# Attention's operand parts through DRAM: one store and 24 loads for twelve stores and four loads

### What is the reference?

```python
def proj(W, b):
    return (hidden_states @ W.T + b).reshape(B, S, H, HD).transpose(0, 2, 1, 3)
q = proj(Wq, bq)
k = proj(Wk, bk)
v = proj(Wv, bv)
...
attn1 = jnp.einsum('bhqd,bhkd->bhqk', q, k)
attn2 = jnp.einsum('bhqd,qkd->bhqk', q, rk2)
attn = jax.nn.softmax((attn1 + attn2) / scale, axis=-1)
w1 = jnp.einsum('bhqk,bhkd->bhqd', attn, v)
w2 = jnp.einsum('bhqk,qkd->bhqd', attn, rv2)
x = (w1 + w2).transpose(0, 2, 1, 3).reshape(B, S, E)
out = x @ Wo.T + bo
```

### What does the change do?

- The parts of a sequence are written to DRAM once, in one transfer of 128 rows; what was repeated by the twelve stores is now read several times, in 24 loads of 8 partitions each. Eight of the loads are issued at each of three steps (from 7 in layers 0 and 2, from 8 in layer 3).
- In layer 3 the store stands at step 7 instead of 6 (behind the store of numerators of that step), and the projection of queries and keys at step 0 instead of 2, that of the values at step 2 instead of 3.
- In layers 2 and 3 the matmuls that add `bv` to the values are gone. Once in each layer `bv @ wo` is computed by a matmul, copied by ScalarE and added to `bo` by VectorE; the output projection adds this row instead of `bo`.

```diff
...
         self.operands = self.keep[:, :, :].rearrange("p t d -> p (t d)").bitcast(BF16)\
             .rearrange("p (w j g n) -> p w j g n", w=2, j=2, g=GROUPS)
-        self.parts_dram = nc.dram_tensor("parts", [2, 2 * len(Q_PARTS) * P * SEQ], BF16).ap()
+        self.parts_dram = nc.dram_tensor("parts", [2, P * PARTS * 2 * SEQ], BF16).ap()
         self.bank = [ctx.enter_context(nc.psum_tensor(f"bank{i}", [P, 512], F32)) for i in range(8)]
         self.scratch = self.sb("scratch", [P, SCRATCH])
         self.used = 0
...
     pe.matmul(to[:, SEQ:2 * SEQ], wk, xk, start=True, stop=True).then_inc(A.proj_full, 1)
-def project_v(pe, A, to, x, wv, bias=None):
+def project_v(pe, A, to, x, wv):
     for kt in range(QT):
-        if bias is not None:
-            pe.matmul(to[:, kt * P:(kt + 1) * P], bias[0], bias[1], start=True, stop=False)
-        ins = pe.matmul(to[:, kt * P:(kt + 1) * P], x[:, kt * P:(kt + 1) * P], wv, start=(bias is None), stop=True)
+        ins = pe.matmul(to[:, kt * P:(kt + 1) * P], x[:, kt * P:(kt + 1) * P], wv, start=True, stop=True)
     ins.then_inc(A.proj_full, 1)
...
     LAG_SHIFT, LAG_TURN, LAG_EXP, LAG_VALUES, LAG_TAKE, LAG_BACK, LAG_DIVIDE, LAG_JOIN, LAG_OUT, LAG_ADD = \
         1, 2, 3, 4, 5, 6, 7, 8, 9, 10
-    STORES, LOADS = 2 * len(Q_PARTS), 2 * 2
-
-    def __init__(self, nc, m, name, weights_ready, raw, lead, fills_at=0, split_at=5, load_at=7, v_taken=2, pad=0, cols=VCOLS, ring=Z_RING):
+    LOADS = 2 * len(Q_PARTS) * 2
+
+    def __init__(self, nc, m, name, weights_ready, raw, lead, fills_at=range(9), split_at=5, load_at=7, v_taken=2, pad=0, cols=VCOLS, ring=Z_RING):
         self.nc, self.m, self.name, self.lead = nc, m, name, lead
         self.weights_ready, self.v_taken = weights_ready, v_taken
         self.pad, self.cols, self.fills_at = pad, cols, fills_at
...
         self.set, self.set_count = sem("set"), 3
         self.parts_stored, self.operands_ready = sem("parts_stored"), sem("operands_ready")
         self.sp_fence = sem("sp_fence")
+        self.bias = m.carve(P)[0:1, :]
+        self.bias_full, self.bias_set, self.bias_ready = sem("bias_full"), sem("bias_set"), sem("bias_ready")
     def sequences(self, eng, one):
         one(0, 0, True, False)
...
     def fill_at(self, step, thunks):
         for n, thunk in enumerate(thunks):
-            if step == self.fills_at + n:
+            if step == self.fills_at[n]:
                 thunk()
     def taken(self, b, n):
...
         def splits(b):
             pool.wait_ge(self.proj_free, self.taken(b, self.v_taken - 1))
-            pool.wait_ge(self.parts_stored, 16 * self.STORES * (b + 1))
+            pool.wait_ge(self.parts_stored, 16 * (b + 1))
             copy(self.parts[0], self.f).then_inc(self.qk_chain, 1)
             pool.wait_ge(self.qk_chain, PARTS * b + 1)
             pool.tensor_tensor(self.left_over, self.f, self.parts[0], ALU.subtract).then_inc(self.qk_chain, 1)
...
             if not second:
                 sp.wait_ge(self.operands_ready, 16 * self.LOADS * (b - 1))
                 sp.sem_inc(self.sp_fence, 1)
-            rows = m.parts_dram[j:j + 1, :].rearrange("o (w h n d q) -> (o h) d w n q", w=2, h=HEADS, n=len(Q_PARTS), d=HD)
-            for which, parts in enumerate((Q_PARTS, K_PARTS)):
-                for place, part in enumerate(parts):
-                    sp.dma_start(rows[:, :, which, place, :], self.split[:, part, which * SEQ:(which + 1) * SEQ])\
-                        .then_inc(self.parts_stored, 16)
-
-        def load_operands(b, j, second):
-            sp.wait_ge(self.parts_stored, 16 * self.STORES * (b + 2))
-            sp.sem_inc(self.sp_fence, 1)
-            if not second:
-                sp.wait_ge(self.sc_full, UNITS * (b - 1))
+            sp.dma_start(m.parts_dram[j:j + 1, :].rearrange("o (p c) -> (o p) c", p=P),
+                         self.split.rearrange("p n c -> p (n c)")).then_inc(self.parts_stored, 16)
+
+        def load_operands(b, j, second, places):
+
+            if 0 in places:
+                sp.wait_ge(self.parts_stored, 16 * (b + 2))
                 sp.sem_inc(self.sp_fence, 1)
-            frm = m.parts_dram[j:j + 1, :].rearrange("o (w g f r q) -> o w f r g q", w=2, g=GROUPS, f=2, r=DEPTH)
-            for which in range(2):
-                for f in range(2):
-                    sp.dma_start(self.qk[HALF * f:HALF * f + DEPTH, which, j, :, :], frm[0, which, f])\
-                        .then_inc(self.operands_ready, 16)
+                if not second:
+                    sp.wait_ge(self.sc_full, UNITS * (b - 1))
+                    sp.sem_inc(self.sp_fence, 1)
+            frm = m.parts_dram[j:j + 1, :].rearrange("o (g f d n w q) -> o g f d n w q", g=GROUPS, f=2, d=HD, n=PARTS, w=2)
+            for place in places:
+                for which, parts in enumerate((Q_PARTS, K_PARTS)):
+                    for f in range(2):
+                        row = HALF * f + HD * place
+                        sp.dma_start(self.qk[row:row + HD, which, j, :, :], frm[0, :, f, :, parts[place], which, :]
+                                     .rearrange("g d q -> d g q")).then_inc(self.operands_ready, 16)
         def one(b, j, first, last):
             for step in range(UNITS):
...
                     at_step(b, step, first, last)
                 if step == self.split_at and not last:
                     store_parts(b + 1, 1 - j, first)
-                if step == self.load_at and not last:
-                    load_operands(b + 1, 1 - j, first)
-
-        sp.sem_inc(self.parts_stored, 16 * self.STORES)
+                if self.load_at <= step < self.load_at + len(Q_PARTS) // 2 and not last:
+                    load_operands(b + 1, 1 - j, first, range(2 * (step - self.load_at), 2 * (step - self.load_at) + 2))
+
+        sp.sem_inc(self.parts_stored, 16)
         store_parts(0, 0, True)
-        load_operands(0, 0, True)
+        load_operands(0, 0, True, range(len(Q_PARTS)))
         if begin is not None:
             begin()
         self.sequences(sp, one)
+
+    def bias_row(self, pe, bv, wo):
+
+        pe.matmul(self.b_out[0:1, 0:P], bv, wo, start=True, stop=True).then_inc(self.bias_full, 1)
+        pe.wait_ge(self.bias_ready, 1)
+
+    def take_bias_row(self, act):
+        act.wait_ge(self.bias_full, 1)
+        act.activation(self.bias, self.b_out[0:1, 0:P], ACT.Copy).then_inc(self.bias_set, 1)
+
+    def add_bias(self, dve, bo):
+        dve.wait_ge(self.bias_set, 1)
+        dve.tensor_tensor(self.bias, self.bias, bo, ALU.add).then_inc(self.bias_ready, 1)
     def f_free(self, eng, b):
...
                     ins.then_inc(A.proj_full, 1)
                 return [first, global_part, query_part, window,
-                        lambda: project_v(pe, A, bank(), x, w["a2_wv"][:, :], (w["ones"][:, :], w["a2_bv"][:, :]))]
-
-            A.tensor(pe, project, w["a2_wo"][:, :], bias=(w["ones"][:, :], w["a2_bo"][:, :]))
+                        lambda: project_v(pe, A, bank(), x, w["a2_wv"][:, :])]
+
+            pe.wait_ge(*weights_ready)
+            A.bias_row(pe, w["a2_bv"][:, :], w["a2_wo"][:, :])
+            A.tensor(pe, project, w["a2_wo"][:, :], bias=(w["ones"][:, :], A.bias))
         @block.scalar
         def _(act):
...
                                          scale=width[:, j, qt, u:u + 1], bias=offset[:, j, qt, u:u + 1])
                 ins.then_inc(square_ready, 1)
+            A.take_bias_row(act)
             A.scalar(act, take_projections, 1.0, before)
         @block.vector
...
                                          ALU.mult).then_inc(window_ready, 1)
                 link.close()
+            A.add_bias(dve, w["a2_bo"][:, :])
             A.vector(dve, weigh, window, shift=(0, 1))
...
 def layer3_attention(nc, m, w, weights_ready, keys_dram, values_dram, outside, rel, rden, tail):
-    A = Heads(nc, m, "a3", weights_ready, 2, lead=1, fills_at=2, split_at=6, load_at=8, pad=OUTER,
+    A = Heads(nc, m, "a3", weights_ready, 2, lead=1, fills_at=(0, 2), split_at=7, load_at=8, pad=OUTER,
               cols=VCOLS + QT * BLOCKS, ring=2 * Z_RING)
     A.sc_free, A.sc_credit = A.z_ready, A.ring
     A.set_count += 2 + 2 * QT
...
                     pe.wait_ge(A.xb_ready, b + 1)
                     project_qk(pe, A, to, w["a3_wq"], w["a3_wk"], x, x)
-                return [first, lambda: project_v(pe, A, bank(), x, w["a3_wv"], (w["ones"][:, :], w["a3_bv"]))]
-
-            A.tensor(pe, project, w["a3_wo"], bias=(w["ones"][:, :], w["a3_bo"]))
+                return [first, lambda: project_v(pe, A, bank(), x, w["a3_wv"])]
+
+            pe.wait_ge(*weights_ready)
+            A.bias_row(pe, w["a3_bv"], w["a3_wo"])
+            A.tensor(pe, project, w["a3_wo"], bias=(w["ones"][:, :], A.bias))
         @block.scalar
         def _(act):
...
                 return [take_qk, lambda: take_v_heads(act, A, b, j, bank())]
+            A.take_bias_row(act)
             A.scalar(act, take_projections, 1.0, shift=(1,))
         @block.vector
```

(5 more changed lines are left out.)

### What does the profiler show before the change?

One profiled execution on the slowest core, in us unless ns is written; L12 is line 12 of the kernel. 1 busy time (PEld: TensorE's weight loads), 2 busy tenths in 40 slices (PEclk: granted clock), 3 DMA queues, 4 the chain that ended last, 5 costly groups with the idle time before them and its releaser, 6 DMA issues. The chain is left out here.

```text
span 4094.6 us, 67726 instructions
## 1 busy us (share of the span) xinstructions
PE 3322.1 (81%) x19041; PEld 2107.6 (51%) x19041; DVE 1950.6 (48%) x7537; ACT 1893.6 (46%) x3871; POOL 480.5 (12%) x638
## 2 busy tenths in 40 slices
PE   3888844669996888886999999777787865579998
PEld 1444432336664555443777777544444444447776
DVE  3888955454445767764111111335555654441111
ACT  2888822332224888873434444334445542233332
POOL 0111101100000111100000000024444520000000
PEclk9899955679996888885999999888778876689999
DMA  4222200000001222210000000166677752200000
GB/s 158 53 61 53 55 1 0 0 0 0 0 0 44 47 47 47 48 30 0 1 0 0 0 0 0 43 239 147 148 159 154 161 124 58 61 19 0 0 0 20
DMA packets 325229, 202.61 MB, mean 49 GB/s; under 512 B 94450, under 2 KB 314724, under 8 KB 324220
## 3 DMA queue, kind: packets, MB, share of 16 engines
q1 hardware_dynamic: 312828, 182.52, 17.9%
q0 software_dynamic: 12288, 18.89, 2.7%
HBM read 88.34 MB, written 112.98 MB: 49 GB/s over the span
## 5 line engine op out<-in xcount | busy, mean ns | idle before, releaser
L1714 PEld LDWEIGHTS bank<-arena,scratch 128*128 128x128 f32 x6144 | 717.5, 192 | 95.7 <-issue 95.7
L1761 DVE SCALAR_TENSOR_TENSOR x<-bank,cw,x 128x128 f32 x896 | 252.3, 344 | 993.3 <-PE bank L1714 993.3
L1714 PE MATMUL bank<-arena,scratch 128*128 128x128 f32 x6144 | 718.3, 275 | 0.0
L1706 PE MATMUL bank<-xnT,arena 128*128 x1536 | 708.4, 596 | 11.7 <-ACTq L1730 11.7
L432 PE MATMUL bank<-ident,scratch 128*128 128x128 f32 x3072 | 557.0, 310 | 105.9 <-ACT scratch L518 34.6
L518 ACT ACTIVATE scratch<-bank 128x512 f32<-128x512 f32 x768 | 458.0, 597 | 162.5 <-PE bank L432 161.8
L432 PEld LDWEIGHTS bank<-ident,scratch 128*128 128x128 f32 x3072 | 361.7, 154 | 303.3 <-issue 171.8
L421 PE MATMUL bank<-keep 48*128 48x256 bf16 x1536 | 325.6, 297 | 161.0 <-DMA keep<-parts 96.9
L1741 ACT ACTIVATE scratch<-bank,w_bup 128x512 f32<-128x512 f32 x384 | 263.9, 687 | 394.3 <-PE bank L1706 394.3
L1706 PEld LDWEIGHTS bank<-xnT,arena 128*128 128x128 f32 x1536 | 282.5, 192 | 313.2 <-issue 312.7
L525 ACT ACTIVATE scratch<-scratch 128x256 f32<-128x256 f32 x768 | 363.3, 513 | 50.7 <-DVE scratch L1131 50.7
(11 more groups left out here) (232 smaller groups left out, 3468.8 us busy)
## 6 DMA issues: line engine op xcount, KB each, us to landing
numerators<-scratch SPq DMA_DIRECT2D x256, 175.0 KB, 4.6
parts<-scratch SPq DMA_DIRECT2D x576, 64.0 KB, 2.1
keep<-parts SPq DMA_DIRECT2D x192, 192.0 KB, 4.2
relative_keys<-scratch SPq DMA_DIRECT2D x32, 832.0 KB, 3.6
arena<-relative_keys POOLq DMA_DIRECT2D x256, 72.0 KB, 3.5
scratch<-numerators SPq DMA_DIRECT2D x32, 384.0 KB, 3.5
arena<-in_W SPq DMA_DIRECT2D x2, 2048.0 KB, 10.6
arena<-in_Wup SPq DMA_DIRECT2D x1, 3072.0 KB, 10.9
```

Source lines behind the costliest of these rows:

```text
L1706: pe.matmul(up_banks[n % ring][0][0:hidden[k], :], w_up(ex, k), x, start=True, stop=True).then_inc(up_full, 1)
L1714: ins = pe.matmul(out_banks[ex % outs][:, t * D:(t + 1) * D], h[0:hidden[k], ex % halves, k, t * P:(t + 1) * P], w_down(ex, k), start=(k = ...
L1761: ins = dve.scalar_tensor_tensor(here, out[:, t, :], cw[:, ds(c * TPC + t, 1), ex:ex + 1].rearrange("p t e -> p (t e)"), here, ALU.mult, A ...
```

### What were the times without the change?

| what | value |
|---|---|
| time, median of 3 runs | 4103.06 us (4095.26 to 4119.89) |
| the profiled execution's own time | 4096.3 us |
| its span in the profile | 4094.6 us |
| busy share of the span: PE, DVE, ACT, POOL | 81%, 48%, 47%, 12% |
| layer 0's attention, slices of 102 us | about 2 to 5 |
| layer 2's attention | about 13 to 18 |
| layer 3's attention | about 27 to 33 |
| stores into `parts`: issues, median from issue to landing | 576, 2.1 us |
| loads from `parts`: issues, median to landing | 192, 4.2 us |
| stores of `numerators`: issues, median to landing | 256, 4.6 us |
| from one sequence's first store into `parts` to the next one's (3004.56 to 3043.96 us, layer 3) | 39.4 us |

### What happened to the run time?

Change in run time: +0.36%.

| | before | changed |
|---|---|---|
| time, median of 20 runs | 4101.07 us (4087.17 to 4119.89) | 4116.03 us (4104.04 to 4133.47) |
| ratio to before, 95% interval | | 1.0036 [1.0021, 1.0051] |
| span of the profiled execution | 4094.6 us | 4127.6 us |
| layer 0, first to last weighing | 82.3 to 522.5: 440.2 us | 80.0 to 546.6: 466.6 us |
| layer 2, first to last weighing | 1302.1 to 1824.3: 522.2 us | 1327.2 to 1823.2: 496.0 us |

What follows compares the result with a forecast made beforehand. Two overlapping transfers, numerator stores and operands, were taken to hold layer 3's loop. Gains of 41 us (layer 3) and 11 us (layer 2), less 15 us (layer 0) and 5 us (bias rows), net 32 us: 4070 us, range 4000 to 4135.

Steps and rivals of the forecast that it cites:

- the operands themselves land about as late as before, or 1 to 2 us later: Layer 3: despite 24 loads replacing four, operands reach TensorE about when they did before, at most 1 to 2 us later.
- the forecast's sum for layer 3: Layer 3: 1 us plus 1.6 us gives 2.6 us gained a sequence, 16 times, about 41 us.
- The way in which the forecast could fail: Layers 0 and 3: operands 3 us later, step 0 wait not paid back; 1.5 us more in 32 sequences, about 4150 us.
- Numerators' stall goes: Layer 3: numerator stores go ahead and between, so VectorE's late stall mostly goes; GpSimd's second band starts some 4 us sooner.
- The projection at step 0: Layer 3: late copied tokens hold two steps, about 2.3 us; earlier GpSimd work outweighs this, leaving 1 us gain.
- The bias matmuls: Values' bias matmuls leave TensorE's order: 1.6 us a sequence in layer 3; layer 2 gains about 0.7 us, 11 us altogether.
- The two bias rows: Computing the folded bias rows for layers 2 and 3 costs some 5 us once.
- Layer 0: Layer 0: the path from split to operands gets some 1 us longer, losing about 15 us.

### Why was the prediction wrong, and in which step?

The forecast was 4070 us; measured were 4116 us, 0.4% slower than before. Some of its terms held, and the largest loss was not among them.

**Main cause.** In layer 3 the changed kernel issues the store of the operand parts at step 7, behind the store of numerators of that step, and SyncE then goes straight to the loads. So the new single store lands while SyncE's queue does nothing else: between 2750 and 3250 us it waits for the landing 49.1 us in 14 sequences, 3.5 us each. Everything behind it comes that much later in the sequence, and TensorE waits 118.4 us for operands in 12 sequences (76.4 us in 13 before), 9.9 us a time for 5.9. With the store alone put back to step 6, it lands while SyncE waits for the numerators of step 7 anyway: the wait for the landing fell to 0.6 us, the period of a sequence from 38.44 to 34.97 us, and the time from 4116.0 to 4062.2 us. One step of placement is worth 54 us by these medians and 45 us by the ratios to the kernel before, three times the whole loss of 15 us: without it the change would have been a gain of 0.7% (ratio 0.9926, 0.9900 to 0.9952).

**The failed step: "the operands themselves land about as late as before, or 1 to 2 us later".** In the forecast's sum for layer 3, a gain of 2.6 us a sequence, late operands have no term of their own; measured was a loss of 2.05 us (36.39 to 38.44), of which the moved store is 3.47 us. Counted from the store the step was right (on average 17.4 us from store to score matmul, 17.3 us before). But the start of that way had moved. The forecast noticed that the numerators' stores now go ahead, booked that as a gain only, and did not date the operands' way from the later store. It also gave no term to the store's landing, of which twelve issues of 7.6 us and the numerators' store behind them had hidden most (SyncE waited 19.6 us for it in 14 sequences before, 49.1 us after).

**The way in which the forecast could fail.** It named operands 3 us later, through 24 serial issues, and a projection at step 0 that isn't paid back. Late operands were the loss in layer 3, but not by that road: the 24 loads took 8.4 us to issue and not the 11.5 us reckoned, the single store 0.35 us and not 0.6 us, and the way as a whole was no longer. That the 4116 us lie inside the stated range owes something to errors that offset each other: a gain in layer 2 that was twice what was forecast, and a loss in layer 3 in place of a gain.

**Numerators' stall goes.** Right: 90.9 us of VectorE's waiting became none. It gave little. With layer 3's steps left as they were, where the landing is covered, the new transfers took 85.4 us of this waiting away in 500 us, and the wait of TensorE for operands grew from 83.3 to 91.3 us. They gained 1.26 us a sequence (34.91 to 33.65), and 11.5 us of time (4061.9 to 4050.4, an amount that the intervals of the two runs do not separate).

**The projection at step 0.** The forecast let it cost about 2.3 us a sequence and be paid back by earlier work of GpSimd, leaving 1 us of gain. The earlier work of GpSimd came: with the new transfers and the old steps the wait for tokens fell from 15.5 to 0.7 us in 500. Measured with the store at step 6 the projections at steps 0 and 2 still cost 1.3 us a sequence of layer 3 and 12 us of time (4062.2 against 4050.4, 21 us by the ratios, whose intervals overlap), although TensorE waits only 6.7 us in 500 for tokens; what costs there was not found. In the changed kernel there is hardly a wait for tokens (1.2 us in 500): in one sequence of it GpSimd copies them at 3071.98 us, within a wait for operands of 11.5 us that ends at 3073.91 us. In a kernel with the store at step 4, where operands came early, TensorE waited 6 us a sequence for the tokens and the time was 4139.4 us.

**The bias matmuls.** Forecast: 1.6 us a sequence in layer 3 and 11 us in layer 2. Measured with the fold alone: 1.5 us a sequence in layer 3, and 25 us in layer 2, over twice the forecast; together 35 us of time by the medians (4061.9 us against 4096.6 us of the kernel before beside it) and 40 us by the ratio (0.9903). In layer 3 the term was right in kind too: TensorE's busy time between 2790 and 3300 us comes to 29.1 us a sequence before and 27.5 us with the fold, its idle time to 7.3 and 7.4 us. In layer 2 two waits became shorter, of which the forecast had only the load on ScalarE: ScalarE's for the values' projection (14.3 to 0.7 us in 470 us) and, behind it in order, VectorE's for ScalarE's squares (86.4 to 62.6 us). The two bias rows, put at 5 us, were not measured by themselves; with the fold alone the stretches ahead of layers 2 and 3, from the last weighing to the first, grew by 3.0 and 1.0 us.

**Layer 0.** Forecast: 15 us lost, since the operands would come later. The mechanism was wrong. No wait of TensorE for operands is left in layer 0 (10.3 us in 400 us before): 24 loads take 8.28 us to issue there, and with the store's 0.35 us and its landing they finish issuing 10.8 us after the store began (332.32 to 343.16 us), against 11.1 us before (319.63 to 330.76 us). Yet its span was 466.6 us in the changed kernel's profile, and 448.0, 451.7, 447.9 and 439.7 us in four other kernels whose layer 0 has the same code, against 440.2, 442.1 and 441.6 us in three with the old transfers. The span goes with TensorE's granted clock between 80 and 520 us: 0.83, 0.93, 0.89, 0.92 and 0.95 with the new transfers, 0.97, 0.98 and 0.96 with the old. Why the clock is granted less was not tested. The five with the same code spread over 27 us, so that much of the 26 us lost in the changed kernel's profile belongs to the single execution.

Taken one after the other, the parts add up, in microseconds a sequence of layer 3 and in time by the ratios (1% is 41 us):

| step | layer 3 period | ratio | time |
|---|---|---|---|
| bias fold | 36.39 to 34.91: -1.48 | 1 to 0.9903 | -40 us |
| new transfers, old steps | 34.91 to 33.65: -1.26 | to 0.9874 | -12 us |
| projections two steps and one step ahead | 33.65 to 34.97: +1.32 | to 0.9926 | +21 us |
| store a step later | 34.97 to 38.44: +3.47 | to 1.0036 | +45 us |
| together | +2.05 | | +15 us |

By the medians as they stand the four times are -35, -12, +12 and +54 us, +19 us in all; the runs are from two chips, and the kernel before took 4096.6 and 4094.5 us beside them and 4101.1 us beside the changed kernel. The second and the third amount are within the noise; the first and the last are not. The order matters: with the old transfers, the new steps together cost 25 us of time (4061.9 to 4086.6), with the new ones 66 us (4050.4 to 4116.0).

The Trainium skill, in "DMA: Bandwidth & Descriptors", section "Latency and other measured facts", says that the way to the target memory and back makes up most of a transfer's fixed cost of about 2 us, and that a heavier load on the memory makes it larger. The changed kernel's trace fits this: the single store's landing has a minimum of 2.3 us and a median of 2.4 us over the kernel, and a longest of 4.9 us. SyncE waited for it 3.5 us a time in layer 3 (longest 4.5 us), where the numerators' store is just ahead, and 1.9 us a time in layer 0 (24.9 us in 13). Whether the memory or the transfer engines are what is loaded there, no run tells apart.

### What carries over to other kernels?

When twelve issues become one, the landing that they had hidden comes to light: issue the store ahead of something that the same queue must wait for or do anyway, so that it lands meanwhile. When a transfer's place in a queue's order changes, date its whole chain from the new start; a gain booked for whatever goes ahead of it is a delay of this one. And before spending effort on one wait, look for the chain right behind it: here the copy of the tokens came only a little before the operands. One step earlier for the store (7 to 6) gained 45 to 54 us, three steps earlier (7 to 4) lost 23 us; the step between was not run.

### What did the runs show of the hardware that was not expected?

- The time to issue a transfer on SyncE's queue differed by form: 0.35 us for the store of 128 rows of 3 KB and for loads of 8 partitions (32 KB), 0.47 us for loads of 48 partitions (192 KB), about 0.6 us for stores of 128 partitions with 64 KB scattered over rows in DRAM. The 24 loads cost 8.3 to 8.4 us and not the 11.5 us that had been worked out from the larger ones.
- Layer 0's sequences in the changed kernel differ in length with the same instructions. From 110 to 410 us the granted clock averages 0.77 and the period is 30.7 us; at 410 to 440 us it is 1.00 (2.4 GHz) and the period that begins at 424.11 us is 26.9 us:

```profile
380.00:410.00 30.00, 27.51 (x181) 14.38 (x181) 23.26 (x86) 22.78 (x55) 4.25 (x5) 0.77 0.12 39
410.00:440.00 30.00, 25.88 (x206) 14.49 (x205) 27.21 (x98) 26.35 (x64) 4.40 (x5) 1.00 0.12 39
```

  (the stretch and its length in us; busy time and instructions of PE, PEld, DVE, ACT, POOL; granted clock, share of the transfer engines, GB/s). TensorE was busy for 92% of the first stretch and 86% of the second. The 0.77 is a mean of the two levels: within one sequence the clock was 0.50 (1.2 GHz) from 304.5 to 312 us and 1.00 from 313.5 to 328.5 us. No wait of TensorE's matmuls between 115 and 405 us was longer than 1.3 us. In the kernel before, TensorE waited for operands in 11 of these sequences, 0.9 us on average, and from 230 to 530 us its clock was 1.00 throughout.
